# Moving the lead-in of the feed forward part into the last slots of attention

## The diff under test

The weight pieces `w1` and `c2` are split one or two slots earlier, and `c1` now follows `c2`, in slot 123 instead of 122. Loads of the first feed forward tiles, their norms, transposes, the low-rank product and the selector products of tile 0 are issued in earlier slots. The norms of tiles 2 and 3 come ahead of the block rank of tile 0. No operation is added or dropped.

```diff
-    out.append(("w1", 0, PIECE, SLOTS - 7, "act", "pool"))
-    out.append(("c1", 0, CH * P, SLOTS - 6, "act", "pool"))
-    out.append(("c2", 0, PIECE, SLOTS - 5, "act", "dve"))
-    out.append(("c2", 1, INTER - PIECE, SLOTS - 4, "act", "dve"))
-    out += [("w1", n, PIECE, SLOTS - 4 + n, "act", "pool") for n in range(1, 7)]
+    out.append(("w1", 0, PIECE, SLOTS - 8, "act", "pool"))
+    out.append(("c2", 0, PIECE, SLOTS - 7, "act", "dve"))
+    out.append(("c2", 1, INTER - PIECE, SLOTS - 6, "act", "dve"))
+    out.append(("c1", 0, CH * P, SLOTS - 5, "act", "pool"))
+    out += [("w1", n, PIECE, SLOTS - 5 + n, "act", "pool") for n in range(1, 7)]
...
@@ SyncE (loads)
-                if s == SLOTS - 6:
-                    load_x2(0)
-                    load_x2(1)
+                if s == SLOTS - 20:
+                    for t in range(3):
+                        load_x2(t)
+                if s == SLOTS - 3:
+                    load_x2(3)
                 if s == SLOTS + 1:
-                    load_x2(2)
-                    load_x2(3)
                     load_x2(4)
@@ GpSimd
-                if s == SLOTS - 4:
+                if s == SLOTS - 14:
                     do_rstd(LN)
                     do_rstd(LN + 1)
-                if s == SLOTS + 1:
+                if s == SLOTS - 1:
+                    do_rstd(LN + 2)
+                if s == SLOTS:
+                    do_rstd(LN + 3)
                     rank(0)
-                if s == SLOTS + 2:
-                    do_rstd(LN + 2)
-                    do_rstd(LN + 3)
                 if s == SLOTS + 3:
                     rank(1)
@@ ScalarE
-                if s == SLOTS - 1:
+                if s == SLOTS - 3:
                     fx_hi(0)
                     fx_hi(1)
-                if s == SLOTS + 1:
+                if s == SLOTS - 1:
                     for k in range(4):
                         sel(0, k)
@@ VectorE
-                if s == SLOTS - 1:
+                if s == SLOTS - 3:
                     fx_lo(0)
                     fx_lo(1)
-                if s == SLOTS:
+                if s == SLOTS - 2:
                     low_rank(0)
                 for n in range(NP):
                     if PIECES[n][3] == s:
                         split(n)
-                if s == SLOTS - 4:
-                    f_stats((0, 1))
-                    f_norm((0, 1))
-                if s == SLOTS + 1:
+                if s in (SLOTS - 16, SLOTS - 15):
+                    f_stats((s - SLOTS + 16,))
+                if s in (SLOTS - 13, SLOTS - 12):
+                    f_norm((s - SLOTS + 13,))
+                if s in (SLOTS - 2, SLOTS - 1):
+                    f_stats((s - SLOTS + 4,))
+                if s == SLOTS - 1:
                     for k in range(4):
                         block_max(0, k)
                     mark_max(0)
-                if s == SLOTS + 2:
+                    f_norm((2,))
+                if s == SLOTS:
+                    f_norm((3,))
                     block_rank(0)
-                if s == SLOTS + 3:
-                    f_stats((2, 3))
+                if s == SLOTS + 1:
                     first_max(0)
                     pick_h(0, 0)
                     pick_h(0, 1)
-                    f_norm((2, 3))
+                    fx_lo(2)
+                    fx_lo(3)
                     block_max(1, 0)
                     block_max(1, 1)
-            pick_h(0, 2)
-            pick_h(0, 3)
-            fx_lo(2)
-            fx_lo(3)
-            block_max(1, 2)
-            block_max(1, 3)
+                    pick_h(0, 2)
+                    pick_h(0, 3)
+                    block_max(1, 2)
+                    block_max(1, 3)
@@ TensorE
-                if s == SLOTS - 2:
+                if s == SLOTS - 3:
                     f_transpose_x(0)
                     f_transpose_x(1)
+                if s == SLOTS - 2:
+                    low_rank(0)
                 if s == SLOTS - 1:
-                    low_rank(0)
-                if s == SLOTS:
                     for k in range(4):
                         selector(0, k)
```

## The program it belongs to

```python
x = x + tanh(g_xattn) * xattn(layernorm(x), ctx, mask, bias, Wq, Wk, Wv, Wo)   # 32 heads of 128
x = x + tanh(g_ffn)   * ffn(layernorm(x), c1_w, c2_w, w1, w2t)

def ffn(xf, c1_w, c2_w, w1, w2t):          # INTER = 1792, blocks of 32, rank 16
    inter = xf @ c1_w.T @ c2_w.T
    blk = inter.reshape(B * T, 56, 32)
    idx = argmax(blk, axis=-1) + arange(0, 1792, 32)   # first maximum of each block
    h = relu(einsum('bkm,bm->bk', w1[idx], xf))
    return einsum('bk,bkm->bm', h, w2t[idx])
```

## Baseline

| | |
|---|---|
| median of 3 runs | 1982.55 us (1980.14 to 1984.99) |
| the profiled execution | 1984.87 us, span 1982.8 us |
| mean granted TensorE clock | 0.989 |
| TensorE busy | 1932.2 us, 97% of the span |
| TensorE weight loads | 1675.9 us, 85% |
| VectorE busy | 1077.1 us, 54% |
| ScalarE busy | 769.4 us, 39% |
| GpSimd busy | 972.0 us, 49% |
| TensorE busy in 1570 to 1580 us | 4.67 us of 10 |
| TensorE busy in 1600 to 1610 us | 1.66 us of 10 |
| TensorE busy in 1660 to 1900 us | 240 us of 240 |

### One profiled run, no edit

How to read it: one execution, slowest core, us unless ns; L and a number is a source line. 1 busy time by engine, 2 the same in 40 slices (tenths; PEclk the granted TensorE clock), 3 DMA queues, 4 the chain that set the end, 5 groups by cost and what they waited for, 6 DMA issues and landing times. The chain is left out here.

```text
span 1982.8 us, 32380 instructions
## 1 busy us (share of the span) xinstructions
PE 1932.2 (97%) x12220; PEld 1675.9 (85%) x12220; DVE 1077.1 (54%) x1748; ACT 769.4 (39%) x1963; POOL 972.0 (49%) x772
## 2 busy tenths in 40 slices
PE   7999999999999999999899999999999869999999
PEld 5999988899988888888788888888888757888887
DVE  5343465333355553334366656765656676676773
ACT  3233333322233333333356555656565532222221
POOL 6766688766688787787322222223222342122110
PEclk8999999999999999999899999999999989999999
DMA  3555665554454554577597767888766331000000
GB/s 121 190 190 168 194 207 190 187 169 150 151 189 172 190 188 172 175 257 230 219 250 255 213 198 272 256 222 271 218 180 186 123 114 54 22 22 22 22 22 17
DMA packets 185578, 329.54 MB, mean 166 GB/s; under 512 B 11856, under 2 KB 118480, under 8 KB 176464
## 3 DMA queue, kind: packets, MB, share of 16 engines
q1 hardware_dynamic: 185424, 327.47, 51.6%
HBM read 214.17 MB, written 113.25 MB: 165 GB/s over the span
## 5 line engine op out<-in xcount | busy, mean ns | idle before, releaser
L1345 PE MATMUL bank<-tokens_hi,wkq_hi 128*128 128x512 f32 x896 | 352.4, 393 | 12.5 <-DVE tokens_lo L979 10.9
L1346 PE MATMUL bank<-tokens_lo,wkq_hi 128*128 128x512 f32 x896 | 351.1, 392 | 0.0
L1347 PE MATMUL bank<-tokens_hi,wkq_lo 128*128 128x512 f32 x896 | 351.1, 392 | 0.0
L664 POOL TENSOR_TENSOR wkq_lo<-raw_wkq,wkq_hi 128x768 fp32r<-128x768 f32 (+1 forms) x128 | 287.8, 2268 | 124.5 <-ACT wkq_hi L773 124.3
L1345 PE MATMUL bank<-wv_s_hi,tokens_hi 128*128 128x256 f32 x896 | 254.3, 284 | 1.5 <-POOL wv_s_lo L664 1.5
L1347 PE MATMUL bank<-wv_s_hi,tokens_lo 128*128 128x256 f32 x896 | 253.5, 283 | 0.0
L1346 PE MATMUL bank<-wv_s_lo,tokens_hi 128*128 128x256 f32 x896 | 253.5, 283 | 0.0
L687 POOL TENSOR_TENSOR bias_mask<-bias_in,mask_add 128x256 f32<-128x256 f32 x128 | 87.5, 684 | 308.2 <-DVE scores L1117 308.2
L1345 PE MATMUL bank<-wo_hi,attn_t_hi 128*128 128x512 f32 x512 | 213.7, 417 | 0.0
L1345 PEld LDWEIGHTS bank<-tokens_hi,wkq_hi 128*128 128x128 f32 x896 | 169.6, 189 | 50.4 <-DVE tokens_lo L979 11.9
L1347 PE MATMUL bank<-wo_hi,attn_t_lo 128*128 128x512 f32 x512 | 201.8, 394 | 0.0
(11 more groups left out here) (115 smaller groups left out, 3910.9 us busy)
## 6 DMA issues: line engine op xcount, KB each, us to landing
k_t<-c SPq DMA_DIRECT2D x128, 256.0 KB, 2.4
v_by_head<-c SPq DMA_DIRECT2D x128, 256.0 KB, 2.2
q_t<-c SPq DMA_DIRECT2D x128, 256.0 KB, 2.2
kt<-k_t SPq DMA_DIRECT2D x16, 2048.0 KB, 8.2
qt<-q_t SPq DMA_DIRECT2D x16, 2048.0 KB, 13.0
v<-v_by_head SPq DMA_DIRECT2D x64, 512.0 KB, 9.0
raw_wkq<-in_wk SPq DMA_DIRECT2D x32, 512.0 KB, 3.9
raw_wv<-in_wv SPq DMA_DIRECT2D x16, 1024.0 KB, 6.0
```

What stands on the lines that cost most here:

```text
L664: pool.tensor_tensor(lo, job_raw(r)[:, a:b, :], hi.bitcast(F32), ALU.subtract)\
L1345: pe.matmul(o, a[0], b[0], start=first_mm, stop=False, skip_group_check=not grouped)
L1346: pe.matmul(o, a[0], b[1], start=False, stop=False, skip_group_check=not grouped)
L1347: return pe.matmul(o, a[1], b[0], start=False, stop=last_mm, skip_group_check=not grouped)
```

## Expected

TensorE was taken to bound the kernel, busy 97% of the span, except in the handover from attention to feed forward, where VectorE sets the pace. 5.3 + 1.7 + 6.3 + 2.1 + 1.0 = 16.4 us, less 1, gives 1967 us, range 1961 to 1975.

## Measured

The kernel needs nearly the same time, 0.39% less.

The kernel with the change took 1974.47 us (median of 6 runs, 1972.02 to 1975.71), the kernel before took 1981.52 us (median of 6, 1979.61 to 1984.99). The ratio is 0.9961, 95% interval 0.9950 to 0.9972. The gain is 1981.52 - 1974.47 = 7.05 us, a little under half of the forecast 15.4 us.

What follows compares the result with a forecast made beforehand.

Steps and rivals of the forecast that it cites:

- Step 1: Last attention slots: moving norms 0 and 1 to slots 112 to 116 removes TensorE's 5.33 us gap and 1.7 us slow clock.
- Step 2: Handover to feed forward: with norms 2 and 3 early, 6.3 us of TensorE's 8.81 us wait goes, 2.5 us stays.
- the rival: Slots 113 to 127: VectorE's moved work, stretched by GpSimd, holds up the probabilities, gives back all the gain, ending at 1985 us.
- Step 3: First matmuls after the 8.81 us gap: the slow clock there, an estimated 2.1 us, goes.
- Step 4: Short TensorE gaps after the long one, 3.9 us, and about 1.3 us before the selectors: mostly stay, 1.0 us gained.
- The 1 us taken off for crowding: Last slots: VectorE gets crowded by the moved work, which takes 1 us off the summed gain of 16.4 us.

## Looking back

### Why the prediction was right about the direction and twice too large

The forecast was 1967 us, a gain of 15.4 us on 1982.55 us; measured were 1974.47 us and 7.05 us. The time lies at the upper end of the stated range, 1961 to 1975 us. It does so because one step came in as forecast and the others hardly at all.

**The main cause of the measured gain** is one gap of TensorE in the last attention slots, where it waited 5.33 us for probabilities while VectorE did the norms of tiles 0 and 1. Moving these two norms out of slot 124, and nothing else, took the kernel from 1982.19 to 1975.90 us (ratio 0.9969, 0.9957 to 0.9982), 6.29 of the 7.05 us of the whole change. Counted inside the traces it was 6.23 of 6.92 us. The matmuls behind the gap had run at the lower clock level, with 0.73 granted in the 10 us around it.

**Step 1, the first gap: 5.3 us and 1.7 us of slow clock go, as norms 0 and 1 move to slots 112 to 116.** Right in mechanism and in size. With that part moved alone the first hidden product of tile 0 came 26.05 - 18.98 = 7.07 us earlier, counted from the same matmul in slot 125. The norms in their new slots cost nothing: no wait of TensorE there, and they took 0.54 and 0.66 us. One refinement: with the norms back in slot 124 and all else moved, the gap was 3.38 us and the kernel still 2.50 us faster than before. So a part of the 5.33 us can also be won by what else was moved; the split of `c2` that left the same slot, 1.01 us, is a candidate that was not tested by itself.

**Step 2, 6.3 us from the gap of 8.81 us, in which TensorE waited for norms 2 and 3.** This is the step that failed. With these norms early, I took the chain that ends last (marking, rank on GpSimd, block rank, two sums, first maximum, pick) at its bare lengths, one behind the other, and left 2.5 us of wait. The gaps between the first and the third hidden product fell only from 9.33 to 8.58 us, a gain of 0.75 us. The change put norms, gated sum and rank into the very microseconds in which GpSimd splits weight pieces 4, 5 and 6. The two norms took 2.62 and 2.58 us and not 0.55 us, and the rank started 3.2 us after its input was ready, as the split of piece 4 stood ahead of it and was itself stretched to 4.25 us. That this is the cause was shown by taking the splits away from GpSimd (ScalarE wrote a plain copy in place of the low part): all three pieces 1968.52 us, piece 4 alone 1971.19 us, pieces 5 and 6 alone 1971.50 us, against 1974.47 us. The third hidden product then started 4.93, 2.88 and 2.08 us earlier. So the late rank (with the stretched norm 2, which was not separated from it) and the stretched norm 3 are two prices that add up. The splits are not the whole of the miss: with all three away the last wait was still 3.78 us, not 2.5. The row that should have warned me was used in the prediction: the norm of 2.56 us in place of 0.55 us. I named it as the rival, for slots 113 to 127, at the price of the whole gain. It struck right behind them, at the price of about 5 us.

**Step 3, 2.1 us of slow clock behind the second gap.** Also wrong: nothing of it was won. With 4.94 us of standstill left after 2.90 and 0.74 us, the granted clock was 0.50 in 1595 to 1600 us and 0.63 in the next 5 us. The twelve matmuls of the third hidden product took 1616.78 - 1612.58 = 4.20 us before and 1604.38 - 1599.65 = 4.73 us after. They took 4.73 us too in the kernel with only norms 0 and 1 moved, where the second gap stood whole, so the difference of 0.5 us can't be put down to the change of that gap. A second drop came that before did not have: the twelve matmuls of the low-rank product of tiles 2 and 3 took 1.50 us before and 1613.59 - 1610.89 = 2.70 us after. Together that is 1.7 us given back, about as much as is lost between the advance of 8.75 us at the third hidden product and the 6.92 us at the end. Neither loss went away with GpSimd's splits: without the three the two groups took 4.79 and 2.70 us. Why the second drop came is open. It was in every kernel with the earlier block search, and not in the one with only norms 0 and 1 moved (1.52 us).

**Step 4, 1.0 us from the short gaps.** Hardly anything came. The gaps of 1.11, 0.90, 1.88 and 1.31 us behind the third hidden product (5.20 us) became 1.16, 1.87 and 2.09 us (5.12 us). Of the short waits for the selectors, the one of 0.32 us before the first hidden product went, but the one of 0.52 us grew to 2.90 us, which is counted in step 2.

**The 1 us taken off for crowding** was far too small, and it was put in the wrong place. The last slots of attention had no new gap; the stretch just behind them paid.

What remains open: how much norms 2 and 3 ahead of the block rank are worth. With them put back behind the picks the kernel took 1974.95 us, no different from 1974.47 us, while its trace has the end 2.0 us later, counted from the same matmul in slot 125. The early norms free the transposes and hold up the block rank, which started 2.66 us sooner without them. No kernel was tried that leaves the exact splits on GpSimd but puts them behind the rank.

### What to carry to other kernels

When work is moved to close a gap, look at what GpSimd does in the place it moves to, and price each norm from SBUF to SBUF, and each VectorE instruction with two SBUF inputs, at the length it has when the other engine is busy. In this case that was 2.6 us for a norm of 0.55 us. A chain that crosses engines (marking on VectorE, rank on GpSimd, block rank on VectorE) is also held up by less urgent work that stands ahead of it in an engine's own order: the rank waited 3.2 us behind a weight split. And split a large change into its parts: here the norms of two tiles were nine tenths of the gain.

### What the runs showed of the hardware that I had not expected

- One VectorE instruction can stand still for nearly the whole of a GpSimd instruction that starts with it: the gated sum took 4.13 us beside a rank of 3.58 us, where it takes 0.75 us alone. It stretches the other way too: a GpSimd split of 2.4 us took 4.25 us when it started 0.03 us behind a VectorE marking of 2.03 us.
- The effect depends on where operands lie: beside a GpSimd rank of 3.86 us the addition of the output projection to `attn_sum`, with one input in PSUM, took 0.68 us, and the gated sum right behind it, with both in SBUF, took 3.33 us.
- The granted clock fell a second time in after, to 0.66 in 1610 to 1615 us. Right before it TensorE had gaps of 1.16 and 1.87 us. Before had gaps of 1.11, 0.90 and 1.88 us in the same place and was granted 1.00 in 1620 to 1630 us; what tells the two apart is not shown.
- The start of the program varies from run to run: one matmul in slot 125 of 128 stood between 1564.09 and 1568.55 us in the traces of eight kernels, though their programs differ only in the last 20 attention slots and behind them. Differences of 1 us need a mark inside the trace, or many runs.
